# Another order of splitting x and h into high and low parts, and other first transfers, in a per-channel two-layer kernel

## The diff under test

- The loop on VectorE splits the first half of x of unit k + 3 before it waits for h of unit k + 1, and the second half after it.
- ScalarE makes one pass over h (h_raw); VectorE casts h_hi from it and then subtracts.
- The first two transfers are wide: parameters of two channels, half of W1 and half of x of unit 0; then the other halves. The second layer's weights of channel 0 come later and are cast by ScalarE.
- One norm pass serves channels 0 and 1. In every pass the product of v and -0.5 is taken once instead of twice.
- Unit 1 gets its own first-stage code in chunks, and so does the first layer 2. The sigmoid table is asked for at the start. There are 7 warmup matmuls instead of 8.

```diff
-            def split_x(unit, slot, fill, free):
-                dve.wait_ge(x_loaded[slot], DMA * fill)
-                if free is not None:
-                    dve.wait_ge(layer1_done, free)
-                for half in range(HALVES):
-                    cols = half_cols(half)
-                    dve.tensor_copy(x_hi[:, slot, cols], x_raw[:, slot, cols]).then_inc(x_hi_done, 1)
-                    dve.wait_ge(x_hi_done, HALVES * (unit - 2) + half + 2)
-                    x_low(slot, cols, x_split)
+            def split_x(unit, slot, half):
+                cols = half_cols(half)
+                dve.tensor_copy(x_hi[:, slot, cols], x_raw[:, slot, cols]).then_inc(x_hi_done, 1)
+                dve.wait_ge(x_hi_done, HALVES * (unit - 2) + half + 1)
                 dve.tensor_tensor(x_lo[:, slot, cols], x_raw[:, slot, cols],
-                                  x_hi[:, slot, cols].bitcast(F32), ALU.subtract).then_inc(done, 1)
+                                  x_hi[:, slot, cols].bitcast(F32), ALU.subtract).then_inc(x_split, 1)
...
             def split_h(unit, slot, free):
-                dve.wait_ge(h_done, 2 * (unit + 1))
+                dve.wait_ge(h_done, unit + 1)
                 if free is not None:
                     dve.wait_ge(layer2_done, free)
+                dve.tensor_copy(h_hi[:, slot, :], h_raw[:, slot, :]).then_inc(h_hi_done, 1)
+                dve.wait_ge(h_hi_done, unit + 1)
                 dve.tensor_tensor(h_lo[:, slot, :], h_raw[:, slot, :], h_hi[:, slot, :].bitcast(F32),
                                   ALU.subtract).then_inc(h_split, 1)
...
                 for k in range(U_BODY):
+                    n = k + SPLIT_LEAD
+                    if not (last and n >= U_BODY):
+                        unit = U_BODY * g + n
+                        dve.wait_ge(x_loaded[n % X_SLOTS], DMA * x_fill(g, n))
+                        if not (first and n < X_SLOTS):
+                            dve.wait_ge(layer1_done, unit - X_SLOTS + 1)
+                        split_x(unit, n % X_SLOTS, 0)
                     if not (last and k + 1 == U_BODY):
                         unit, slot = U_BODY * g + k + 1, (k + 1) % H_SLOTS
                         split_h(unit, slot, None if first and k + 1 < H_SLOTS else J * (unit - H_SLOTS + 1))
-                    n = k + SPLIT_LEAD
                     if not (last and n >= U_BODY):
-                        unit = U_BODY * g + n
-                        split_x(unit, n % X_SLOTS, x_fill(g, n),
-                                None if first and n < X_SLOTS else unit - X_SLOTS + 1)
+                        split_x(U_BODY * g + n, n % X_SLOTS, 1)
...
                 act.wait_ge(layer1_done, unit + 1)
                 if free is not None:
-                    act.wait_ge(layer2_done, J * free)
-                act.activation(h_hi[:, slot, :], h_psum[:, slot, :], ACT_FN.Relu,
-                               **norm(0, w_slot)).then_inc(h_done, 1)
+                    act.wait_ge(h_split, free)
                 act.activation(h_raw[:, slot, :], h_psum[:, slot, :], ACT_FN.Relu,
                                **norm(0, w_slot)).then_inc(h_done, 1)
...
+            first = slice(0, LP + LEAD_PART)
+            second = slice(LP + LEAD_PART, LP + HALVES * LEAD_PART)
+            sp.dma_start(lead_raw[:, first], lead[:, first]).then_inc(lead_loaded[0], DMA)
+            sp.dma_start(lead_raw[:, second], lead[:, second]).then_inc(lead_loaded[1], DMA)
+            for n in range(HALVES):
+                sp.dma_start(x_raw[:, 1, half_cols(n)], x[1, :, half_cols(n)]).then_inc(x1_loaded[n], DMA)
+            sp.dma_start(w_raw[:, 0, FW:], weights[0, :, FW:]).then_inc(w0_loaded, DMA)
...
             split_h(0, 0, None)
-            split_x(2, 2, 1, None)
+            dve.wait_ge(act_w_hi, 1)
+            dve.tensor_tensor(w_lo[:, 0, FW:], w_raw[:, 0, FW:], w_hi[:, 0, FW:].bitcast(F32),
+                              ALU.subtract).then_inc(w0_split, 1)
+            dve.wait_ge(x_loaded[2], DMA)
+            split_x(2, 2, 0)
+            split_x(2, 2, 1)
             bodies(dve, body)
```

More of the change, by code:

```diff
@@ L23, with build @@
 KINDS = 5
-WARMUPS = 8
-NORM_STEPS = 15
-def build(nc, x, weights, params, out, channels, dim, inter, blocks):
+WARMUPS = 7
+FIRST_STEPS = 13
+NORM_STEPS = 14
+def build(nc, lead, x, weights, params, out, channels, dim, inter, blocks):
     J = dim // P
@@ L36, in build @@
     HC = J * NB // HALVES
+    LW = FW // HALVES
+    LP = W_SLOTS * KINDS * GROUPS
+    LEAD_X = LP + LW
+    LEAD_PART = LW + HC
     assert inter == P and J == 4 and U_BODY % X_SLOTS == 0 and U_BODY % H_SLOTS == 0
@@ L56, in build @@
         y_out = sb("y_out", [P, X_SLOTS, J * NB])
+        lead_raw = sb("lead_raw", [P, LP + HALVES * LEAD_PART])
         par = sb("par", [P, channels, KINDS, GROUPS])
         par_now = sb("par_now", [P, W_SLOTS, KINDS, GROUPS])
-        consts = sb("consts", [P, 3, GROUPS])
+        consts = sb("consts", [P, 3, W_SLOTS, GROUPS])
         veps = sb("veps", [P, W_SLOTS, GROUPS])
@@ L65, in build @@
         warm = sb("warm", [P, P + NB], BF16)
+        table = sb("table", [P, 1])
         h_psum = ctx.enter_context(nc.psum_tensor("h_psum", [P, H_SLOTS, NB], F32))
@@ L69, in build @@
         spare_psum = ctx.enter_context(nc.psum_tensor("spare_psum", [P, NB], F32))
-        x0_loaded = [sem(f"x0_loaded{j}") for j in range(J)]
+        lead_loaded = [sem(f"lead_loaded{n}") for n in range(HALVES)]
         x1_loaded = [sem(f"x1_loaded{n}") for n in range(HALVES)]
-        w0_loaded = [sem(f"w0_loaded{n}") for n in range(3)]
+        w0_loaded = sem("w0_loaded")
         x_loaded = [sem(f"x_loaded{s}") for s in range(X_SLOTS)]
@@ L76, in build @@
         out_stored = [sem(f"out_stored{s}") for s in range(X_SLOTS)]
-        par_first = sem("par_first")
         par_rest = sem("par_rest")
@@ L87, in build @@
         w_split = sem("w_split")
+        act_w_hi = sem("act_w_hi")
         act_x_hi = sem("act_x_hi")
-        x0_split = sem("x0_split")
+        first_x_hi = sem("first_x_hi")
+        first_x_split = sem("first_x_split")
         x_hi_done = sem("x_hi_done")
@@ L92, in build @@
         h_done = sem("h_done")
+        h_hi_done = sem("h_hi_done")
         h_split = sem("h_split")
@@ L96, in build @@
         y_done = sem("y_done")
-        W0_PARTS = (slice(0, inter), slice(inter, FW), slice(FW, 2 * FW))
         block = ctx.enter_context(nc.Block())
@@ L113, in half_cols, with lead_weights, lead_x @@
             return slice(n * HC, (n + 1) * HC)
+        def lead_weights(n):
+            at = LP + n * LEAD_PART
+            return lead_raw[:, at:at + LW]
+        def lead_x(j):
+            n, m = divmod(j, J // HALVES)
+            at = LP + n * LEAD_PART + LW + m * NB
+            return lead_raw[:, at:at + NB]
         def x_fill(g, k):
@@ L135, in body @@
                         unit = U_BODY * g + k + LOAD_LEAD
-                        sp.wait_ge(x_split, HALVES * (unit - X_SLOTS))
+                        sp.wait_ge(x_split, HALVES * (unit - X_SLOTS - 1))
                         load_x(unit, (k + LOAD_LEAD) % X_SLOTS)
@@ L141, in body @@
                         if first and k == 0:
-                            sp.wait_ge(w0_split, 3)
+                            sp.wait_ge(w0_split, HALVES + 1)
                         else:
@@ L170, in _ @@
             load_weights(1, 1)
+            load_x(4, 0)
             sp.dma_start(par[:, W_SLOTS:, :, :], params[:, W_SLOTS:, :, :]).then_inc(par_rest, DMA)
-            sp.wait_ge(x0_split, J)
-            load_x(4, 0)
-            sp.wait_ge(x_split, HALVES)
+            sp.wait_ge(first_x_split, 2 * J)
             load_x(5, 1)
@@ L183, in _, with set_norm @@
         def _(pool):
-            def set_norm(channel, slot, number, free):
-                done = [NORM_STEPS * number]
+            def set_norm(kinds, slots, before, number, free):
+                done = [before]
                 def step(instruction):
@@ L192, in step @@
                     pool.wait_ge(norm_step, done[0])
[L193 to L198, removed]
+                b, gamma, beta, mean, var = (kinds[:, :, n, :] for n in range(KINDS))
+                scale, bias = (norm_now[:, slots, n, :] for n in range(2))
+                v, r, f = veps[:, slots, :], rinv[:, slots, :], fix[:, slots, :]
+                eps, minus_half, three_halves = (consts[:, n, slots, :] for n in range(3))
                 step(pool.tensor_tensor(v, var, eps, ALU.add))
                 step(pool.tensor_tensor(r, v, minus_half, ALU.pow))
+                step(pool.tensor_tensor(v, v, minus_half, ALU.mult))
                 for _ in range(2):
@@ L204, in set_norm @@
                     step(pool.tensor_tensor(f, f, v, ALU.mult))
-                    step(pool.tensor_tensor(f, f, minus_half, ALU.mult))
                     step(pool.tensor_tensor(f, f, three_halves, ALU.add))
@@ L212, in set_norm @@
```

(141 more changed lines are left out.)

## The computation

```python
h = jnp.einsum('bdc,cid->bci', x, W1) + b1[None]
h = (h - m1[None]) * (g1[None] * jax.lax.rsqrt(v1 + EPS)[None]) + be1[None]
h = jax.nn.relu(h)
y = jnp.einsum('bci,cdi->bcd', h, W2) + b2[None]
y = (y - m2[None]) * (g2[None] * jax.lax.rsqrt(v2 + EPS)[None]) + be2[None]
w = jax.nn.sigmoid(jnp.transpose(y, (0, 2, 1)))
```

## Baseline

| what | value |
|---|---|
| median time | 1435.55 us |
| profiled execution, its time / its span | 1434.23 us / 1432.4 us |
| TensorE matmuls, busy | 1417.6 us (99%), 6155 instructions |
| VectorE, busy | 1224.0 us (85%) |
| ScalarE, busy | 1063.0 us (74%) |
| GpSimd, busy | 617.9 us (43%) |
| VectorE, idle ahead of the split of h (L273) | 173.4 us in 256 instructions, ended by ScalarE's h_raw (L410) |
| one ScalarE pass over h (L408, L410) | 780 and 771 ns |
| VectorE, x_hi (L265) and x_lo (L256), half a unit | 687 and 1221 ns |
| transfers | 571.41 MB, 399 GB/s |
| granted TensorE clock | 0.999 |
| parameters of the first two channels landed | 7.05 us |
| norm values of channel 0 ready, first relu starts | 16.22 us, 16.25 us |
| split of h of unit 0 (L273) starts | 17.73 us |
| first layer 1 matmul of channel 1 | 32.76 us, right behind w_lo of that channel |
| one channel in the loop | 22.11 us (from 695.61 to 717.72 us) |

### Profiler output for the unedited kernel

The page is one execution under the profiler, slowest core; times in us unless marked ns, Lnnn a source line. Parts: engine busy times, 40 slices in busy tenths (PEclk is TensorE's granted clock), DMA queues, the critical chain, the costliest instruction groups (busy, mean ns, idle before and its releaser), DMA issues.

```text
span 1432.4 us, 24941 instructions
## 1 busy us (share of the span) xinstructions
PE 1417.6 (99%) x6155; PEld 1150.4 (80%) x6155; DVE 1224.0 (85%) x1412; ACT 1063.0 (74%) x1544; POOL 617.9 (43%) x1095
## 2 busy tenths in 40 slices
PE   8999999999999999999999999999999999999998
PEld 5888888888888888888888888888888888888887
DVE  7888888888888888888888888888888888888885
ACT  5777777777777777777777777777777777777777
POOL 7635435344354353443534534435344354353430
PEclk9999999999999999999999999999999999999999
DMA  9999999999999999999999999999999999999996
GB/s 348 425 416 401 405 406 399 408 401 400 407 402 404 400 400 410 400 405 402 402 404 405 401 407 399 403 406 397 409 402 401 407 401 406 403 399 409 399 404 253
DMA packets 85115, 571.41 MB, mean 399 GB/s; under 512 B 9584, under 2 KB 10096, under 8 KB 20080
## 3 DMA queue, kind: packets, MB, share of 16 engines
q1 hardware_dynamic: 84528, 570.23, 99.4%
q10 hardware_dynamic: 576, 1.05, 0.3%
HBM read 302.81 MB, written 268.44 MB: 399 GB/s over the span
## 4 chain that ended last, share of the span: by engine, by line
PE 97%; DVE 1%; POOL 1%; ACT 1%; issue 0%; DMA 0%; SPq 0%; ACTq 0%; DVEq 0%; POOLq 0%
PE h_psum L334 17%; PE h_psum L336 16%; PE h_psum L335 16%; PE y_psum L376 16%; PE y_psum L374 16%; PE y_psum L375 16%; DVE x_lo L256 0%; DMA par<-params 0%; ACT y_out L422 0%; DVE x_hi L265 0%; DVE h_lo L273 0%; POOL rinv L200 0%; ACT h_hi L408 0%; ACT h_raw L410 0%; POOL fix L203 0%
## 5 line engine op out<-in xcount | busy, mean ns | idle before, releaser
L422 ACT ACTIVATE y_out<-y_psum,norm_now 128x512 f32<-128x512 f32 x1024 | 712.7, 786 | 0.0
L256 DVE TENSOR_TENSOR x_lo<-x_raw,x_hi 128x1024 fp32r<-128x1024 f32 (+1 forms) x514 | 627.6, 1221 | 19.0 <-ACT x_hi L441 1.2
L408 ACT ACTIVATE h_hi<-h_psum,norm_now 128x512 fp32r<-128x512 f32 x256 | 199.8, 780 | 359.5 <-PE h_psum L336 349.6
L334 PE MATMUL h_psum<-x_hi,w_hi 128*128 128x512 f32 x1020 | 403.9, 396 | 5.4 <-DVE x_lo L256 1.9
L374 PE MATMUL y_psum<-h_hi,w_hi 128*128 128x512 f32 x1024 | 398.3, 389 | 1.7 <-DVE h_lo L273 1.7
L375 PE MATMUL y_psum<-h_lo,w_hi 128*128 128x512 f32 x1024 | 398.2, 389 | 0.0
L376 PE MATMUL y_psum<-h_hi,w_lo 128*128 128x512 f32 x1024 | 398.2, 389 | 0.0
L336 PE MATMUL h_psum<-x_hi,w_lo 128*128 128x512 f32 x1020 | 397.3, 390 | 0.0
L335 PE MATMUL h_psum<-x_lo,w_hi 128*128 128x512 f32 x1020 | 397.2, 389 | 0.0
L265 DVE CAST x_hi<-x_raw 128x1024 fp32r<-128x1024 f32 x508 | 348.8, 687 | 0.0
L210 POOL TENSOR_TENSOR norm_now<-par_now,rinv 128x5 f32<-128x5 f32 x64 | 36.7, 574 | 685.9 <-ACT y_out L422 685.8
(11 more groups left out here) (38 smaller groups left out, 430.6 us busy)
## 6 DMA issues: line engine op xcount, KB each, us to landing
x_raw<-x SPq DMA_DIRECT2D x254, 1024.0 KB, 8.5
out<-y_out SPq DMA_DIRECT2D x254, 1024.0 KB, 7.9
w_raw<-weights SPq DMA_DIRECT2D x63, 512.0 KB, 9.0
out<-y_out SPq DMA_DIRECT2D x7, 256.0 KB, 2.7
x_raw<-x ACTq DMA_DIRECT2D x4, 256.0 KB, 5.6
x_raw<-x SPq DMA_DIRECT2D x2, 512.0 KB, 7.6
par<-params SPq DMA_DIRECT2D x1, 775.0 KB, 13.8
w_raw<-weights SPq DMA_DIRECT2D x1, 256.0 KB, 7.2
```

Of the source, the lines that this page charges most:

```text
L256: dve.tensor_tensor(x_lo[:, slot, cols], x_raw[:, slot, cols], x_hi[:, slot, cols].bitcast(F32), ALU.subtract).then_inc(done, 1)
L334: pe.matmul(acc, wh, xh, start=j == 0, stop=False)
L408: act.activation(h_hi[:, slot, :], h_psum[:, slot, :], ACT_FN.Relu, **norm(0, w_slot)).then_inc(h_done, 1)
L422: act.activation(y_out[:, slot, chunk(j)][:, cols], y_bank(j, n)[:, cols], ACT_FN.Sigmoid, **norm(1 + j, w_slot)).then_inc(y_done, 1)
```

## Forecast, written ahead of the run

TensorE was taken to bound the kernel. From 1435.55 us, 18.6 us for stalls at 60 channel heads and 0.8 us at the start were subtracted, giving 1416.1 us; predicted 1416 us, range 1412 to 1428.

## Measured

Faster: a run takes 1.6% less time than it did.

The kernel after takes 1412.1 us (median of 4 runs, 1411.98 to 1412.23) against 1435.67 us before (4 runs, 1435.5 to 1436.15): ratio 0.9835, 95% interval 0.9818 to 0.9852. It is faster by 23.6 us, 1.65%.

The account below looks back on a forecast made before the run.

Parts of the forecast that it names:

- the stall at a channel's head: TensorE at each channel's head in the loop: 0.31 us lost to the late weight split, in 60 channels.
- The rival, that a third wait costs this much in any case: Channel heads: the extra wait costs 0.31 us whenever its semaphore comes; only the start gains, 1434.8 us; same 0.08.
- that term, 18.6 us: TensorE in the loop: 0.31 us lost at the head of each of 60 channels would go.
- The start, 0.8 us: Up to channel 1: h of unit 0 some 2.8 us earlier, less VectorE's added work; about 0.8 us stay.
- The end: After the loop: the sum has no term for it; only loop and start gains are subtracted.
- VectorE at 94%: VectorE over the whole kernel: 107 us of added casts take it from 1224 to 1331 us, still under TensorE.
- The fear that it would need more than TensorE per channel: VectorE, all 64 channels: with waits, say 0.2 us over TensorE's 22.11, making it the limit: 1448 us; slower 0.05.
- w_lo would be over 1.5 us earlier: VectorE in the loop: less x work behind h and ScalarE's single pass make w_lo ready more than 1.5 us earlier.
- the loop hides work of TensorE's queue behind a late semaphore: Channel heads: the loop seems to show queue work hidden by an early semaphore; the last body loses nothing.

## Review

### Why the time fell, and why the forecast fell short

The main cause. TensorE is busy 99% of the time, and 60 times in the loop, at each channel's head, the low part of the new weights (w_lo, made by VectorE) was ready 0.21 us too late for the weight load that waits for it. Each time TensorE lost 0.34 us: 22.10 us per channel before, 21.76 after, 60 x 0.344 = 20.6 us of the 22.0 by which the traces differ. Splitting the weights one unit earlier, with nothing else of the change, took 1413.2 us against 1435.0. Half of x ahead of the wait for h, and nothing else, took 1414.0 us. With that order kept and dummy work on VectorE that made w_lo 0.23 us late again, the kernel took 1438.4 us, and with w_lo 0.85 us late 1477.0.

The forecast was 1416 us with a range from 1412 to 1428, and the kernel took 1412.1. With the ratio of 0.9835 on the 1435.55 us from which the sum started it is 1411.9, just under the range. The forecast gain was 19.4 us, the measured one 23.6. Of the 4.2 us between them 1.9 lie between the first matmul of channel 1 and the last layer 1 (20.46 gained there, 18.6 forecast), 0.1 in the start, 0.6 in the end, and 1.6 in no trace. Point by point:

- That the stall at a channel's head is the late split of the weights, and goes when the split is earlier: right, by the four kernels above. The rival, that a third wait costs this much in any case, was wrong: with the wait in place and w_lo 5.2 us early, the loss was nil.
- The size of that term, 18.6 us: too small by 2. This is the step that failed. I took the loss from two odd pieces of the chain of waits (0.05 + 0.49 - 0.23 = 0.31 us, times 60). The matmuls just behind the stall follow each other a hundredth or so more slowly too, and the chain shows them as 0.23 or 0.24. The length of a channel, 22.10 us against 96 x 0.2267 = 21.76, has all of it: 0.34 us. Both numbers were in the trace of before.
- The start, 0.8 us: 0.92 measured, by the steps that the forecast named. VectorE took up h of unit 0 2.9 us earlier (14.85 against 17.73), forecast 2.8; its three casts of h and the late w_lo of channel 0 took 2.0 us back, and channel 1 began at 31.84 instead of 32.76.
- The end was put at nothing, without a reason. ScalarE's relu of the last unit stands in the chain there, and one pass instead of two shortened the end by 0.62 us. With ScalarE's second pass put back the end was 0.6 us longer again.
- VectorE at 94%, still not the limit: right, 1325.3 us of 1410.4. The fear that it would need more than TensorE per channel did not come true; its wait for h fell from 173.4 to 43.1 us.
- That w_lo would be over 1.5 us earlier: right, it went from 0.21 us late to 1.9 early. But the forecast let order and single pass work together. In the loop the order alone is enough, and the single pass nearly so: with the order undone and the single pass kept, w_lo was 0 to 0.08 us early and the kernel took 1413.9 us; with two passes and the new order w_lo was 1.66 us early and it took 1411.5. I had expected the first of these at 1418 us or more and was wrong: w_lo 0.21 us earlier was about all that was missing.
- That the loop hides work of TensorE's queue behind a late semaphore was read from the last body, where nothing was lost. That comparison did not show it, as w_lo there came only 0.03 us late for its place, against 0.21 in the loop. The longest dummy work gives a better one within one kernel: the load came 0.23 us after w_lo at the loop's heads and 0.05 us after at the two heads in code that is written out. There w_lo was 0.64 us late and cost about 0.6 us, in the loop it was 0.85 us late and cost 0.99. So the excess belongs to the loop; which of the loop's instructions makes it, no run isolated. In the loop the load came 0.22 to 0.23 us after w_lo whether w_lo was 0.21, 0.23 or 0.85 us late, and 0.12 us after where w_lo was just in time.
- The remaining 1.6 us between the medians' difference (23.6) and that of the traces (22.0) stand in no trace. The kernel before varied between 1433.9 and 1436.3 us over its executions; what varies is open. With the loop, the start and the end sized as measured the forecast would have been 1413.5 us, so a part of the miss stays unexplained.

### What to carry to other kernels

When one engine is 99% busy, compare the length of a repeated stage with its instruction count times their usual distance: the difference, times the number of stages, is what there is to win, and odd pieces of the chain alone give too little. A stall that the profile calls "issue" can still be a late semaphore, as the 0.47 us ahead of the load at 695.61 was: look for the operand whose last writer ends just before it, and move that writer earlier by any means. When several parts of a change each remove the same lateness, their gains do not add; the cheapest one is enough, here an order of instructions that costs no work.

### What the runs showed of the hardware

- In the loop a result that misses the place of its weight load costs TensorE 0.14 us more than its lateness (0.21 late cost 0.34, 0.23 cost 0.37, 0.85 cost 0.99), while 0.08 us early cost nothing and just on the edge cost 0.08. In code written out, 0.64 us late cost about 0.6. The first matmul after such a late load is shown with 0.49 us instead of 0.39, and the next starts 0.33 us after it instead of 0.227.
- When in time, the load stands one matmul ahead of its own (706.56 beside a matmul, its own at 706.79). By the Trainium skill, TensorE: Matmul & The Clock Gate, section "Architectural detail: the array is 16× 32×32, not 1× 128×128", TensorE's queue can pull weight loads ahead of matmuls in flight; the trace agrees where the semaphore had come, while the late heads of the kernel before show load and matmul starting together (695.61).
- VectorE's times stayed as they were when its busy share went from 85 to 94%: x_hi took 687 ns before and after, x_lo 1221 and 1225. GpSimd's did not: its power of 128x5 values took 1577 ns in the mean before, 1825 after, and 1581 in the kernel after with ScalarE's second pass put back. Its total moved without any change in VectorE's work too, from 618 us before to 778 us where only the weights were split earlier. What sets GpSimd's times here is open; the chain holds it only in the start.
